# First layer's front: ScalarE normalises x for three of four groups, VectorE scales and shifts whole groups, the modulation weights come in two transfers, GpSimd adds the output biases later

## The chip, the cores and the metric

The kernel runs on all 8 cores of one Trainium2 chip. Every core runs the same program on its own inputs, and nothing is exchanged between them. The metric is device time in microseconds (us) of the slowest core. The engines are named as the profile names them: PE is TensorE, PEld its weight load, DVE is VectorE, ACT is ScalarE, POOL is GpSimd, SP is SyncE, which issues the transfers.

## The reference, cut to what matters

Two transformer layers with adaptive layer norms (the modulation). Each core holds one of the two batch entries, 2048 tokens of 128 features. The change is in the first lines of layer 0:

```python
mod = (_silu(L0_c) @ L0_wmod).reshape(2, 6, 1, -1)   # L0_wmod: 128 x 768
sa, ca, ga, sb, cb, gb = (mod[:, k] for k in range(6))
ga = (2 * (ga >= 0) - 1) * jnp.maximum(jnp.abs(ga), 0.25)
h = _layernorm(x) * (1 + ca) + sa                    # "a1", then modulated
x = x + ga * attn(h)                                 # attn begins with a second layer norm "a2"
...
def attn(x):                                         # the h of above
    x_norm = _layer_norm(x, ln1_w, ln1_b)            # "a2"
    Q, K = elu(x_norm @ q_w.T + q_b) + 1, elu(x_norm @ k_w.T + k_b) + 1
    V = x_norm @ v_w.T + v_b
    return x + (causal linear attention of Q, K, V) @ o_w.T + o_b   # then norm "b" and an MLP
```

After layer 0 come an expert layer over all tokens, layer 1 with softmax attention, and another expert layer.

## The kernel before, in words

The program is written for each engine by hand. Each engine runs its instructions in the order of the text, and semaphores tie the engines together. Nothing is scheduled by a planner.

The 2048 tokens are 16 tiles of 128, in 4 groups of 4 tiles. `X[:, gs(g), :]` is the x of group g, `H1` holds h of each group, `Z` the output of norm a2. Several names are parts of a large buffer, and the profile prints them by the buffer: `H1`, `XNT`, `QK`, `EXPS`, `RELU`, `ATS`, `KVS` and layer 0's `SIGNS` all appear as LATE; PSUM banks appear as pair.

Transfers: SP issues c, the modulation weights `WMOD` (384 KB), x of group 0 (256 KB), `FIRST` (the small weights of layer 0, 265.5 KB), x of groups 1 to 3, then larger ones.

The modulation: ACT takes the silu of c (L677), DVE spreads it (L918), PE multiplies it with `WMOD` (L1440, 512 columns, and L1441, 256 columns), ACT copies the six parts to `MOD` (L691 to L699); `s_mod` counts when SA and CA are there. POOL turns GA and GB into signed gates in four operations (`gates`, L588, L589, L592, L595).

A group's way through the front is then:

- DVE `first(g)`: statistics of x (L938, L947, L952). POOL `rsqrt("a1", g)`: RSTD by a power (L574).
- DVE `centred(g)` (L973), four instructions, one for each tile: (x - mean) * (1 + ca). DVE `shifted(g)` (L982), four instructions: times RSTD, plus sa; then the statistics of norm a2 (L938, L947, L951, L952).
- POOL `rsqrt("a2", g, True)`: RSTD (L574) and SHIFT = -mean * RSTD (L582). ACT `second(g)` (L682), four instructions: Z.
- PE `attention_input(g)` turns Z (L1456), ACT copies it to XNT (L715), PE `project(g)` makes Q, K (L1480) and V (L1488). ACT `features(g)` (L726) and DVE `valued(g)` (L997), `features(g)` (L1003).
- PE `turn_keys0(g)` (L1500), ACT `keys_by_token(g)` copies K to KTOK (L711), PE `kv_products(g)` (L1511), DVE `kv_states(g)` (L1020, L1023). PE `scores(g)` (L1523), DVE `masked(g)` (L1028). PE `attend(g)` (L1536, L1541), DVE `attended(g)` (L1036 to L1041) with the statistics of norm b.
- POOL `output_bias(g)` (L602) adds o_b to H1 once Z is made; `attended(g)` waits for it (`s_h1o`).

PE's order in the front is: attention_input(0), project(0), attention_input(1), the turned modulation parts (L1451), turn_keys0(0), scores(0), kv_products(0), project(1), attention_input(2), attend(0), scores(1), turn_keys0(1), project(2), three products whose result nobody reads (L1595), attention_input(3), and so on. `attention_input(2)` waits for `masked(0)` (`s_atm`), since it writes a bank that masked(0) reads, and likewise `attention_input(3)` for `masked(1)`.

Of the kernel before, what the change touches and what calls it, by code (L numbers as in the profile page):

```python
# [142 lines left out]
def build(nc, d, out):  # L143
    with ExitStack() as ctx:
# [1816 lines left out]
```

## Time and profile before

| what | value |
|---|---|
| median of 3 runs | 309.29 us (309.09 to 319.42) |
| the profiled execution's own time | 310.42 us |
| its span on the slowest core (core 5), first to last instruction | 308.7 us |
| spans of cores 0 to 7 | 305.8, 302.8, 307.5, 305.0, 304.4, 308.7, 305.4, 303.9 us |
| mean granted TensorE clock of cores 0 to 7 | 0.851, 0.906, 0.876, 0.882, 0.883, 0.869, 0.878, 0.872 |
| busy share on core 5 | PE 77%, DVE 67%, ACT 49%, POOL 29% |

The 1.7 us between 308.7 and 310.42 lie outside the first and last instruction. Times in rows are us from the start of the core's span. In a row of the timeline stand start, duration, engine, line, operation, output<-inputs, shapes, how many instructions it merges (x4), and in brackets how long the engine had been idle before it and what released it. Where instructions of one group merge, the duration is from the first start to the last end. A matmul of 32-bit data is recorded as two.

### The profile page before, as it was taken

The page shows a single profiled execution, that of the slowest core. Times are in us where ns is not written, and L with a number is a line of the kernel's source. Part 1 is how long each engine was busy: PE and PEld are TensorE (multiplying, and loading weights), DVE is VectorE, ACT ScalarE, POOL GpSimd, SP SyncE. Part 2 cuts the span into 40 slices and gives each one's busy share as a digit, 9 for nine tenths or more (in the row PEclk, how much of TensorE's full clock was granted, in tenths as well). Part 3 has the DMA queues.
Part 4 walks back from the last instruction along what each step waited for, and adds up shares of the span by engine and source line. Part 5 has one row for each costly group of instructions (what it writes and reads, how often), then busy time and mean ns, then how long its engine had stood idle before and what let it go on. Part 6 is the DMA issues. An engine that isn't in the chain of part 4 may idle for free.

```text
span 308.7 us, 4850 instructions; the slowest of 8 cores (302.8 to 308.7 us)
## 1 busy us (share of the span) xinstructions
PE 238.3 (77%) x1664; PEld 155.7 (50%) x1664; DVE 206.0 (67%) x641; ACT 152.7 (49%) x280; POOL 88.7 (29%) x103
## 2 busy tenths in 40 slices
PE   0539799999993388934866699786789999999983
PEld 0217556554440233834756533232457888777761
DVE  0899976488454530079794857879567777877773
ACT  2438166434544202003658779888525456545450
POOL 6259242634411050014320006767530000500000
PEclk9999699999998559975557758999977999999996
DMA  6999910006019940061000003445300430000001
GB/s 135 274 339 338 323 42 2 2 0 255 18 34 307 306 172 2 4 146 75 1 0 0 3 0 104 105 139 169 104 0 1 138 138 2 0 0 2 0 0 34
DMA packets 9287, 28.66 MB, mean 93 GB/s; under 512 B 1128, under 2 KB 3624, under 8 KB 8240
## 3 DMA queue, kind: packets, MB, share of 16 engines
q1 hardware_dynamic: 9264, 28.36, 29.2%
q8 instruction: 13, 0.21, 0.3%
q14 instruction: 10, 0.08, 0.1%
HBM read 28.08 MB, written 0.28 MB: 92 GB/s over the span
## 4 chain that ended last, share of the span: by engine, by line
PE 44%; DVE 32%; ACT 10%; issue 5%; DMA 4%; POOL 3%; DVEq 0%; SPq 0%; ACTq 0%
PE pair L1865 7%; PE pair L1556 5%; PE pair L1567 4%; DVE STATS L938 4%; PE pair L1876 4%; DVE PROB L1386 4%; PE pair L1677 3%; DVE PROB L1283 3%; ACT HPART L898 3%; DVE HPART L1380 2%; PE pair L1695 2%; PE pair L1796 2%; DVE MV L947 2%; ACT PROB L873 2%; DMA WMOD<-in_wmod 2%
## 5 line engine op out<-in xcount | busy, mean ns | idle before, releaser
L1865 PE MATMUL pair<-FTPART,WPART 128*128 128x512 f32 x192 | 50.9, 404 | 0.4 <-DVE RL L1337 0.4
L659 POOL TENSOR_TENSOR WPART<-WG,WPART 128x512 fp32r<-128x512 f32 x24 | 31.1, 1322 | 68.7 <-ACT WPART L909 36.4
L574 POOL TENSOR_TENSOR RSTD<-VAR,HALF 128x4 f32<-128x4 f32 x25 | 26.4, 1056 | 69.8 <-DVE VAR L952 69.7
L1865 PEld LDWEIGHTS pair<-FTPART,WPART 128*128 128x128 f32 x192 | 37.6, 196 | 8.7 <-issue 0.4
L898 ACT ACTIVATE HPART<-PROB 128x512 fp32r<-128x512 f32 x32 | 20.3, 634 | 32.8 <-DVE PROB L1386 32.8
L873 ACT ACTIVATE PROB<-pair 128x1024 f32<-128x1024 f32 x34 | 32.4, 1028 | 5.7 <-PE pair L1796 4.0
L1380 DVE TENSOR_TENSOR HPART<-PROB,HPART 128x512 fp32r<-128x512 f32 x32 | 23.3, 729 | 16.3 <-ACT HPART L898 15.4
L1876 PE MATMUL pair<-HPART,WPART 128*128 128x512 f32 x96 | 28.6, 407 | 3.7 <-DVE HPART L1380 3.7
L1283 DVE TENSOR_TENSOR PROB<-PROB,MASK 128x128 f32<-128x128 f32 (+1 forms) x34 | 22.1, 671 | 6.2 <-ACT PROB L873 6.2
L1796 PE MATMUL pair<-PROB,VQ 128*32 128x512 f32 (+15 forms) x256 | 19.7, 421 | 6.7 <-DVE PROB L1283 6.4
L1386 DVE TENSOR_TENSOR PROB<-pair,PROB 128x512 f32<-128x512 f32 x32 | 21.9, 684 | 2.6 <-PE pair L1865 2.5
L1876 PEld LDWEIGHTS pair<-HPART,WPART 128*128 128x128 f32 x96 | 17.7, 192 | 9.9 <-DVE HPART L1380 6.7
L903 ACT ACTIVATE PROB<-pair 128x512 f32<-128x512 f32 x32 | 18.7, 585 | 1.1 <-PE pair L1865 1.1
L682 ACT ACTIVATE ZA<-H,SHIFT,RSTD 128x128 f32<-128x128 f32 x16 | 6.6, 480 | 19.2 <-POOL SHIFT L582 19.2
L1556 PE MATMUL pair<-LATE,SECOND 128*128 128x512 f32 x32 | 15.4, 612 | 0.0
L1731 PE MATMUL pair<-WQKV,FT 128*128 128x128 f32 x32 | 11.1, 448 | 5.3 <-ACT FT L820 3.3
L1796 PEld LDWEIGHTS pair<-PROB,VQ 128*32 128x32 f32 x256 | 6.6, 111 | 17.0 <-DVE PROB L1283 11.0
L1567 PE MATMUL pair<-LATE,SECOND 128*128 128x512 f32 x32 | 14.4, 592 | 0.0
L739 ACT ACTIVATE LATE<-pair,FIRST 128x512 f32<-128x512 f32 x16 | 11.0, 687 | 5.9 <-PE pair L1556 5.7
L1781 PE MATMUL pair<-SCRATCH,KPAIR 64*128 64x512 bf16 (+15 forms) x128 | 12.8, 307 | 0.9 <-ACT PROB L873 0.9
L1456 PE MATMUL pair<-IDENT,Z 128*128 128x128 f32 x32 | 6.1, 325 | 8.4 <-ACT Z L682 6.2
L1717 PE MATMUL pair<-IDENT,ZA 128*128 128x128 f32 x16 | 4.4, 430 | 9.9 <-ACT ZA L682 9.9
(249 smaller groups left out, 452.4 us busy)
## 6 DMA issues: line engine op xcount, KB each, us to landing
W<-in_w SPq DMA_DIRECT2D x4, 2048.0 KB, 22.0
LATE<-in_w SPq DMA_DIRECT2D x4, 2048.0 KB, 12.3
WG<-in_wg SPq DMA_DIRECT2D x8, 256.0 KB, 2.8
WG<-in_wu SPq DMA_DIRECT2D x8, 256.0 KB, 3.3
WG<-in_wd SPq DMA_DIRECT2D x8, 256.0 KB, 3.8
VQ<-shares SPq DMA_DIRECT2D x8, 256.0 KB, 3.3
X<-in_x SPq DMA_DIRECT2D x4, 256.0 KB, 8.1
WMOD<-in_wmod SPq DMA_DIRECT2D x2, 384.0 KB, 18.1
```

What stands on the lines that cost most here:

```text
L574: rstd = pool.tensor_tensor(RSTD[:, g, :], VAR[:, g, :], HALF[:, :], ALU.pow)
L659: i = pool.tensor_tensor(WPART[1][:, m % RING, k, :], WG[:, m % 2, k, :], WPART[0][:, m % RING, k, :], ALU.subtract)
L873: act.activation(PROB[:, u % 4], PAIRS[u % 3][:, :, :], ACT.Exp, scale=SIM_SCALE).then_inc(s_p, 1)
L898: act.activation(HPART[0][:, k % HALVED, :], HS[:, k % HIDDEN, :], ACT.Copy).then_inc(s_hhi, 1)
L1283: dve.tensor_tensor(first, first, mask, ALU.mult).then_inc(s_pm, 1)
L1380: dve.tensor_tensor(HPART[1][:, k % HALVED, :], HS[:, k % HIDDEN, :], HPART[0][:, k % HALVED, :], ALU.subtract).then_inc(s_hlo, 1)
L1386: dve.tensor_tensor(HS[:, n % HIDDEN, :], up_bank(n), SILU[:, n % 2, :], ALU.mult).then_inc(s_hs, 1)
L1556: pe.matmul(BANK[2 + c % 2], F1W[:, P * c:P * (c + 1)], XNT[:, GW * g:GW * (g + 1)], start=True, stop=True).then_inc(s_f1, 1)
L1567: i = pe.matmul(ffn_bank(g), F2W[:, c, :], GH[:, g % 2, c, :], start=(c == 0), stop=(c == FC - 1))
L1796: i = pe.matmul(BANK[6 + q][32 * h:32 * (h + 1), GW - w:GW], VQ[:, kt, QH * q + h, :], PROB[:, u % 4, bank, at:at + w], start=(kt == 0), s ...
L1865: i = pe.matmul(bank, WPART[w][:, m % RING, k, P * c:P * (c + 1)], FTPART[f][:, :], start=(step == 0), stop=(step == 2))
L1876: i = pe.matmul(out_bank(m), WPART[w][:, m % RING, 2, P * c:P * (c + 1)], HPART[f][:, n % HALVED, :], start=(c + step == 0), stop=(c == FC ...
```

## The change

1. Transfers: `WMOD` comes in two parts. Columns 0 to 255 (SA and CA, 128 KB) come where the whole came, columns 256 to 767 (256 KB) behind x of group 0 and ahead of `FIRST`. PE makes three products of 256 columns in place of one of 512 and one of 256, and ACT waits for each in turn.
2. Groups 1 to 3: in place of `centred` and `shifted`, ACT normalises x into H1 (`first_norm(g)`, four instructions like those of `second(g)`), and DVE's new `modulated0(g)` multiplies the whole group by 1 + ca and adds sa in two instructions of 128x512, then takes the statistics of a2. For this POOL makes SHIFT for a1 too, and DVE NEGMEAN. Group 0 stays as it was. Both norms' power steps now share one semaphore, with a counter.
3. Orders: DVE takes `first(2)` before `modulated0(1)` and `first(3)` before `modulated0(2)`; `modulated0(3)` stands behind `features(1)`, where `shifted(3)` stood. On POOL `rsqrt("a1", 3)` comes ahead of the output biases, `output_bias(0)` waits for the first state of `kv_states(0)` (`s_kvs`), and `output_bias(1)` comes behind `joined(0)`.

```diff
             sp.dma_start(CT[:, :], d["c"]).then_inc(s_wm, 16)
-            sp.dma_start(WMOD[:, :], d["wmod0"]).then_inc(s_wm, 16)
+            sp.dma_start(WMOD[:, 0:2 * P], d["wmod0"][:, 0:2 * P]).then_inc(s_wm, 16)
...
                 if g == 0:
+                    sp.dma_start(WMOD[:, 2 * P:], d["wmod0"][:, 2 * P:]).then_inc(s_wmod1, 16)
                     sp.dma_start(FIRST[:, :], d["first"]).then_inc(s_w, 16)
...
             rsqrt("a1", 0)
-            rsqrt("a1", 1)
+            rsqrt("a1", 1, True)
             rsqrt("a2", 0, True)
-            rsqrt("a1", 2)
+            rsqrt("a1", 2, True)
             rsqrt("a2", 1, True)
             gates(MOD, 0)
             rsqrt("a2", 2, True)
+            rsqrt("a1", 3, True)
+            pool.wait_ge(s_kvs, 1)
             output_bias(0)
-            output_bias(1)
-            rsqrt("a1", 3)
             rsqrt("a2", 3, True)
             rsqrt("b", 0)
             joined(0)
+            output_bias(1)
             output_bias(2)
...
+            def first_norm(g):
+                normalise("a1", g, lambda t: X[:, t, :], lambda t: H1[:, t, :])
+
             modulation(MOD, 0)
             value_output()
+            first_norm(1)
             second(0)
             for g in range(GROUPS):
                 attention_input(g)
+                if g + 2 < GROUPS:
+                    first_norm(g + 2)
                 if g:
                     keys_by_token(g - 1)
                 if g + 1 < GROUPS:
...
+            def modulated0(g):
+
+                dve.wait_ge(LNS["a1"]["z"], g)
+                dve.wait_ge(s_mod, 1)
+                dve.tensor_tensor(H1[:, gs(g), :], H1[:, gs(g), :], across(MOD[:, CA, :]), ALU.mult).then_inc(s_centred, 1)
+                dve.wait_ge(s_centred, g + 1)
+                dve.tensor_tensor(H1[:, gs(g), :], H1[:, gs(g), :], across(MOD[:, SA, :]), ALU.add).then_inc(s_h1, 1)
+                dve.wait_ge(s_h1, g + 1)
+                stats("a2", g, h_at(g))
...
             first(1)
             shifted(0)
-            centred(1)
             first(2)
-            shifted(1)
-            centred(2)
-            shifted(2)
+            modulated0(1)
+            first(3)
+            modulated0(2)
             dve.wait_ge(s_voc, 1)
             valued(0)
             features(0)
-            first(3)
             columns()
             kv_states(0)
             masked(0)
-            centred(3)
             valued(1)
             features(1)
-            shifted(3)
+            modulated0(3)
             attended(0)
```

ACT, from the end of the value weights to the features of group 0 and on. LATE<-X is `first_norm`, Z<-LATE is `second`, LATE<-pair,FIRST of 128x512 is the copy to XNT, of 128x256 the features, KTOK is `keys_by_token(0)`. Before:

```order
L682 ACTIVATE Z<-LATE,SHIFT,RSTD 128x128 x4
L715 ACTIVATE LATE<-pair0,FIRST 128x512
L682 ACTIVATE Z<-LATE,SHIFT,RSTD 128x128 x4
L726 ACTIVATE LATE<-pair1,FIRST 128x256 x4
L715 ACTIVATE LATE<-pair0,FIRST 128x512
L711 ACTIVATE KTOK<-pair2 128x256
L682 ACTIVATE Z<-LATE,SHIFT,RSTD 128x128 x4
```

The same stretch of ACT now:

```order
L687 ACTIVATE LATE<-X,SHIFT,RSTD 128x128 x4
L687 ACTIVATE Z<-LATE,SHIFT,RSTD 128x128 x4
L722 ACTIVATE LATE<-pair0,FIRST 128x512
L687 ACTIVATE LATE<-X,SHIFT,RSTD 128x128 x4
L687 ACTIVATE Z<-LATE,SHIFT,RSTD 128x128 x4
L733 ACTIVATE LATE<-pair1,FIRST 128x256 x4
L722 ACTIVATE LATE<-pair0,FIRST 128x512
L687 ACTIVATE LATE<-X,SHIFT,RSTD 128x128 x4
L718 ACTIVATE KTOK<-pair2 128x256
L687 ACTIVATE Z<-LATE,SHIFT,RSTD 128x128 x4
```

Three times four instructions came in; the last of them, group 3's, stands ahead of `keys_by_token(0)` and of `second(2)`.

POOL, from the norm a2 of group 1 (s_var_a2) through the gates to the first output bias (its line reads FIRST). Before:

```order
L574 TENSOR_TENSOR RSTD<-VAR,HALF 128x4 [waits s_var_a2]
L582 TENSOR_TENSOR SHIFT<-NEGMEAN,RSTD 128x4 [waits s_pow_a2]
L588 TENSOR_SCALAR LATE<-MOD 128x256 [waits s_gates]
L589 TENSOR_SCALAR LATE<-LATE 128x256
L592 TENSOR_SCALAR LATE<-LATE 128x256 [waits s_sign]
L595 TENSOR_TENSOR MOD<-LATE 128x2x128 [waits s_sign]
L574 TENSOR_TENSOR RSTD<-VAR,HALF 128x4 [waits s_var_a2]
L582 TENSOR_TENSOR SHIFT<-NEGMEAN,RSTD 128x4 [waits s_pow_a2]
L602 TENSOR_TENSOR LATE<-LATE,FIRST 128x512 [waits s_w,s_z_a2]
```

The same stretch of POOL now:

```order
L578 TENSOR_TENSOR RSTD<-VAR,HALF 128x4 [waits s_var_a2]
L586 TENSOR_TENSOR SHIFT<-NEGMEAN,RSTD 128x4 [waits s_pow_a2]
L592 TENSOR_SCALAR LATE<-MOD 128x256 [waits s_gates]
L593 TENSOR_SCALAR LATE<-LATE 128x256
L596 TENSOR_SCALAR LATE<-LATE 128x256 [waits s_sign]
L599 TENSOR_TENSOR MOD<-LATE 128x2x128 [waits s_sign]
L578 TENSOR_TENSOR RSTD<-VAR,HALF 128x4 [waits s_var_a2]
L586 TENSOR_TENSOR SHIFT<-NEGMEAN,RSTD 128x4 [waits s_pow_a2]
L578 TENSOR_TENSOR RSTD<-VAR,HALF 128x4 [waits s_var_a1]
L586 TENSOR_TENSOR SHIFT<-NEGMEAN,RSTD 128x4 [waits s_pow_a2]
L606 TENSOR_TENSOR LATE<-LATE,FIRST 128x512 [waits s_w,s_z_a2,s_kvs]
```

The pair for a1 of group 3 (s_var_a1) now stands behind the gates and a2 of group 2, and the output bias waits for one thing more.

## Rows read from the trace of the kernel before

**Rows 1.** Windows, core 5: stretch, length, busy by engine, granted clock, DMA share, GB/s

```profile
35.00:40.00 5.00, 5.00 (x26) 3.48 (x27) 4.59 (x24) 0.99 (x3) 1.20 (x2) 0.50 0.82 282
...
70.00:80.00 10.00, 10.00 (x34) 4.95 (x33) 7.47 (x28) 5.65 (x8) 4.64 (x5) 1.00 0.55 211
```

**Rows 2.** Timeline, core 5, PE: kv_products(0), attention_input(2), attention_input(3)

```profile
28.23 0.67 PE L1511 MATMUL pair<-VX,KTOK 128*64 128x129 f32 x8
...
32.99 0.86 PE L1456 MATMUL pair<-IDENT,Z 128*128 128x128 f32 x4 [2.15 <-DVE LATE L1028]
...
43.96 0.60 PE L1456 MATMUL pair<-IDENT,Z 128*128 128x128 f32 x4
```

**Rows 3.** Timeline, core 2: first(1) on DVE, attention_input(2) and (3) on PE

```profile
10.87 0.87 DVE L938 BATCH_NORM_STATS2 STATS<-X 128x6 f32<-128x128 f32 x4
...
32.21 0.63 PE L1456 MATMUL pair<-IDENT,Z 128*128 128x128 f32 x4 [0.61 <-DVE LATE L1028]
...
40.99 0.63 PE L1456 MATMUL pair<-IDENT,Z 128*128 128x128 f32 x4 [0.73 <-DVE LATE L1028]
```

**Rows 4.** Timeline, core 5, ACT and DVE, 7 to 16 us

```profile
7.28 0.20 ACT L677 ACTIVATE CSIL<-CT 128x2 f32<-128x2 f32 x1 [5.19 <-DMA WMOD<-in_wmod]
...
10.58 1.14 DVE L973 SCALAR_TENSOR_TENSOR LATE<-X,MV,MOD 128x128 f32<-128x128 f32 x4 [0.81 <-ACT MOD L692]
...
11.64 0.86 DVE L938 BATCH_NORM_STATS2 STATS<-X 128x6 f32<-128x128 f32 x4
...
13.10 1.14 DVE L982 SCALAR_TENSOR_TENSOR LATE<-LATE,RSTD,MOD 128x128 f32<-128x128 f32 x4
...
15.81 0.16 DVE L952 TENSOR_SCALAR VAR<-MV 128x4 f32<-128x4 f32 x1
```

**Rows 5.** Timeline, core 0, DVE, the start of first(1)

```profile
10.71 0.87 DVE L938 BATCH_NORM_STATS2 STATS<-X 128x6 f32<-128x128 f32 x4 [0.36 <-DMA X<-in_x]
```

**Rows 6.** Line L522, core 5, the issue of x of group 1

```profile
L522 SPq DMA_DIRECT2D X<-in_x x1: 432/432/432, 2.7 to 2.7; - x1
...
DMA to landing us min/median/max: 7.0/7.0/7.0
```

**Rows 7.** Timeline, core 5, DVE, single operations of the front and one at 103.75 us

```profile
25.97 1.19 DVE L1003 SCALAR_TENSOR_TENSOR LATE<-LATE 128x512 f32<-128x512 f32 x1
...
28.46 1.20 DVE L952 TENSOR_SCALAR VAR<-MV 128x4 f32<-128x4 f32 x1
...
30.80 0.28 DVE L1020 COPY LATE<-pair 64x129 f32<-64x129 f32 x1
...
32.09 0.76 DVE L1028 TENSOR_TENSOR LATE<-pair,CAUSAL 128x256 f32<-128x256 f32 x2
...
40.88 0.75 DVE L1028 TENSOR_TENSOR LATE<-pair,CAUSAL 128x256 f32<-128x256 f32 x2
...
103.75 0.69 DVE L1138 TENSOR_TENSOR Z<-Z 128x512 f32<-128x512 f32 x1
```

**Rows 8.** Timeline, core 5, POOL, 16 to 31 us

```profile
16.05 1.04 POOL L574 TENSOR_TENSOR RSTD<-VAR,HALF 128x4 f32<-128x4 f32 x1 [1.73 <-DVE VAR L952]
17.24 0.20 POOL L582 TENSOR_TENSOR SHIFT<-NEGMEAN,RSTD 128x4 f32<-128x4 f32 x1
...
22.72 1.19 POOL L588 TENSOR_SCALAR LATE<-MOD 128x256 f32<-128x256 f32 x1
...
26.57 1.48 POOL L574 TENSOR_TENSOR RSTD<-VAR,HALF 128x4 f32<-128x4 f32 x1
...
28.35 2.51 POOL L602 TENSOR_TENSOR LATE<-LATE,FIRST 128x512 f32<-128x512 f32 x2
```

**Rows 9.** Timeline, core 5, ACT, 17 to 28 us

```profile
17.54 1.65 ACT L682 ACTIVATE Z<-LATE,SHIFT,RSTD 128x128 f32<-128x128 f32 x4 [4.02 <-POOL SHIFT L582]
20.39 0.78 ACT L715 ACTIVATE LATE<-pair,FIRST 128x512 f32<-128x512 f32 x1 [1.21 <-PE pair L1456]
...
27.69 0.38 ACT L711 ACTIVATE KTOK<-pair 128x256 f32<-128x256 f32 x1 [0.82 <-PE pair L1500]
```

More of the change, by code:

```diff
@@ L1 @@
+import itertools
 from contextlib import ExitStack
@@ L528, in _ @@
                 sp.dma_start(W1[:, e, :], d["w1"][:, e, :]).then_inc(s_w1, 16)
-            sp.wait_ge(s_modp, 2)
+            sp.wait_ge(s_modp, 3)
             sp.dma_start(WMOD[:, :], d["wmod1"]).then_inc(s_wmod1, 16)
@@ L570, in _ @@
             pool.memset(VQ[:, :, :, :], 0.0).then_inc(s_zero, 1)
+            powers = itertools.count(1)
             def rsqrt(ln, g, shifted=False):
@@ L577, in rsqrt @@
                     return
-                rstd.then_inc(LNS[ln]["pow"], 1)
-                pool.wait_ge(LNS[ln]["pow"], ln_count(ln, g))
+                rstd.then_inc(LNS["a2"]["pow"], 1)
+                pool.wait_ge(LNS["a2"]["pow"], next(powers))
                 apart(pool)
@@ L686, in modulation @@
             def modulation(MOD, layer):
-                row = lambda part: BANK[((2, 6), (6, 7))[layer][part // 4]][:, P * (part % 4):P * (part % 4 + 1)]
+                row = lambda part: (BANK[(2, 3, 6)[part // 2]][:, P * (part % 2):P * (part % 2 + 1)] if layer == 0 else
+                                    BANK[(6, 7)[part // 4]][:, P * (part % 4):P * (part % 4 + 1)])
                 size = SIGNS[layer][:, 2:4, :]
-                act.wait_ge(s_modp, 2 * layer + 1)
+                act.wait_ge(s_modp, (1, 4)[layer])
                 act.activation(MOD[:, SA, :], row(SA), ACT.Copy)
                 act.activation(MOD[:, CA, :], row(CA), ACT.Identity, bias=1.0).then_inc(s_mod, 1)
+                act.wait_ge(s_modp, (2, 4)[layer])
                 act.activation(MOD[:, GA, :], row(GA), ACT.Copy)
@@ L695, in modulation @@
                 act.activation(size[:, 0, :], row(GA), ACT.Abs)
-                act.wait_ge(s_modp, 2 * layer + 2)
+                act.wait_ge(s_modp, (3, 5)[layer])
                 act.activation(MOD[:, CB, :], row(CB), ACT.Identity, bias=1.0)
@@ L949, in moments @@
                 dve.wait_ge(s["stats"], 2 * ln_count(ln, g))
-                if ln in ("a2", "d2"):
+                if ln in ("a2", "d2") or ln == "a1" and g:
                     dve.tensor_scalar(NEGMEAN[:, g, :], MV[:, g, :, 0], -1.0, None, ALU.mult)
@@ L1435, in _ @@
             pe.wait_ge(s_const, 3)
-            pe.wait_ge(s_wm, 32)
             pe.wait_ge(s_crow, 2)
@@ L1441, in modulate @@
                 pe.matmul(banks[1][:, 0:2 * P], CROW[:, layer, :], WMOD[:, GW:6 * P], start=True, stop=True).then_inc(s_modp, 1)
-            modulate(0, (BANK[2], BANK[6]))
+            for n, bank in enumerate((BANK[2], BANK[3], BANK[6])):
+                if n == 0:
+                    pe.wait_ge(s_wm, 32)
+                else:
+                    pe.wait_ge(s_wmod1, 16)
+                pe.matmul(bank[:, 0:2 * P], CROW[:, 0, :], WMOD[:, 2 * P * n:2 * P * (n + 1)], start=True, stop=True).then_inc(s_modp, 1)
             pe.wait_ge(s_w, 16)
@@ L1642, in _ @@
             expert_input(2)
-            pe.wait_ge(s_wmod1, 16)
+            pe.wait_ge(s_wmod1, 32)
             pe.wait_ge(s_x2, GROUPS)
```

## The prediction, made before the change was run

> **What bounds the kernel now.** I first looked where the end is decided. PE is full from about 43 us to about 90 us on core 5, the slowest; the row of 70 to 80 us shows 10.00 of 10 us busy [rows 1], and behind it comes a rigid chain through the experts and layer 1. So a microsecond won or lost ahead of PE's full stretch comes out at the end almost whole, and the question is when PE can start attention_input(3), the last point in the front at which it waits. Everything the change touches lies ahead of that.
>
> Next I followed the front backwards by who released whom. On core 5 attention_input(2) starts at 32.99 us after 2.15 us idle, released by DVE's masked(0) [rows 2]; on core 2 it starts at 32.21 us after 0.61 us idle, by the same [rows 3]. DVE is the engine that works without a gap up to there. Its start is set by transfers: on core 5 centred(0) waits 0.81 us for SA and CA, which wait for WMOD, there at 7.28 us [rows 4]; on core 0 first(1) waits for its x until 10.71 us [rows 5].
>
> Last the clock. After its idle 2.15 us core 5 shows a granted clock of 0.50 from 35 to 40 us (1.2 instead of 2.4 GHz) [rows 1], and from attention_input(2) to (3) it takes 43.96 - 32.99 = 10.97 us [rows 2]. Core 2, which waited 0.61 us there, takes 40.99 - 32.21 = 8.78 us, 0.73 of it waiting for masked(1), so 8.05 us of PE work [rows 3]. The half clock costs PE 2.9 us there.
>
> I measure all from the start of first(1), t0: 11.64 us on core 5 [rows 4], 10.87 on core 2 [rows 3], 10.71 on core 0 [rows 5]. attention_input(2) stands at t0 + 21.35 on core 5 and t0 + 21.34 on core 2, attention_input(3) at t0 + 32.3 and t0 + 30.1.
>
> **The two transfers (t0).** WMOD's first third should land earlier than 7.28 us and its product takes half as long, so centred(0) no longer waits for it; x of group 0 has 256 KB less ahead. But x of group 1 has the same bytes ahead of it as before, and one more issue (about 0.5 us each). On core 5 it landed at 2.7 + 7.0 = 9.7 us [rows 6], so t0 falls from 11.64 to between 9.7 and 10.8; I take 10.0, since centred(0) (1.1 us) then ends about there: 1.6 us won. On core 0 t0 is already that landing: nothing won, up to 0.5 lost. Core 2 lies between, 0.2 won. This part helps the late cores and not the others.
>
> **DVE.** centred and shifted take 1.06 (11.64 - 10.58) and 1.24 us with the step to the next. modulated0 takes two operations of the size of the row at 103.75, 0.69 us each [rows 7], and a step of 0.1 behind each: 1.58. That is 0.7 us less for each of three groups, less 0.1 for NEGMEAN. With the statistics modulated0 takes 0.69 + 0.1 + 0.69 + (15.97 - 14.24) = 3.21 us to the end of VAR. The output biases ran from 28.35 to 30.86 [rows 8] and with them a VAR took 1.20 instead of 0.16 us [rows 4, 7]; that stall of 1.0 us goes. What is late next is not DVE, though:
>
> **ACT and POOL, step by step from t0** [rows 4, 7, 8, 9]:
> - VAR of a2(0): 15.97 - 11.64 + 0.08 = 4.41. Z starts 1.57 later (17.54 - 15.97): 5.98. The copy to XNT starts 2.85 behind that (20.39 - 17.54) and ends at 9.61. Only then comes first_norm(2), 1.65: 11.26.
> - DVE: first(1), shifted(0), first(2) (1.54), modulated0(1): VAR of a2(1) ends at 4.33 + 1.54 + 3.21 = 9.08. DVE does first(3) and waits for first_norm(2); modulated0(2) has its VAR at 11.36 + 3.21 = 14.57.
> - POOL: a power with SHIFT takes 1.39 (16.05 to 17.44). a2(1) is done at 10.55, the gates take 3.85 (22.72 to 26.57): 14.40. a2(2) 14.65 to 16.04. Only behind it a1(3): 17.43, though its VAR has been there since about 10.5.
> - ACT stands in first_norm(3) from then: 17.53 to 19.18. Behind it wait keys_by_token(0) (0.38, to 19.55), which could have gone at about 16.6, and second(2).
> - PE's kv_products(0), 0.67: 20.27. It stood at t0 + 16.6 (28.23 - 11.64) before. kv_states(0), 1.29 (32.09 - 30.80), and masked(0), 0.76: 22.42. attention_input(2) 0.14 behind: **t0 + 22.56, 1.2 us later than the 21.35 of before**.
>
> So the wait moved: from DVE's busy row to ACT's order, held by POOL's. modulated0(3), behind masked(0), gives 0.7 back: masked(1) starts 8.79 - 1.06 - 1.24 + 1.58 = 8.07 behind masked(0) (8.79 is 40.88 - 32.09), ends at 21.66 + 8.07 + 0.75 = 30.5, and PE's own 8.05 give 22.56 + 8.05 = 30.6. attention_input(3) thus stands at t0 + 30.6 at full clock, against 30.1 on core 2 and 32.3 on core 5 before.
>
> **PE's clock.** features(0) ends at about 14.57 + 1.3 = 15.9, and PE was at kv_products 1.07 behind its end before (28.23 - 27.16), so it is idle from about 17.0 to 19.6, 2.6 us. The one comparable idle stretch, 2.15 us, was followed by half clock on core 5, and 0.61 us on core 2 was not [rows 2, 3]. Now the low clock would meet project(1) too, and PE has no 0.7 us of waiting left to absorb it. Bounds: 0 (the clock stays), and 2.9 us (all of core 5's loss). I take about half, 1.4, since the core whose long idle is shown is one of eight.
>
> **What costs nothing.** ACT's 3 x 1.65 us otherwise: before first_norm(3) it has the idle 4.02 us ahead of second(0). If that cover were gone each would cost 1.65. output_bias(0) needs 1.3 us between the first kv state and attended(0), some 6 us later; output_bias(1) comes behind joined(0), and attended(1) waits for it; that is in PE's full stretch [rows 1], which should cover its 1.3 us (half of the 2.51 [rows 8]).
>
> **The sum.** Own time of the profiled execution 310.42 us, span 308.7. Core 5: t0 -1.6, attention_input(3) 30.6 + 1.4 - 32.3 = -0.3: about -1.9, span 306.8. Core 2 (span 307.5): -0.2 + 30.6 + 1.4 - 30.1 = +1.7, span 309.2; with the full 2.9 it is 310.7, with none 307.8. The slowest core is then one like core 2, and the span goes from 308.7 to 307.8 to 310.7, likeliest 309.2 to 310.7, about +1.2. Against the own time that is 311.6; the median of the runs shown, 309.29, is 1.1 us below it, so the forecast there is **310.5 us**.
>
> **A rule that speaks against it.** When POOL ran its two-input additions, a one-step DVE operation took 1.20 us, and L1003 (both inputs in SBUF) took 1.19 us, ending as the gates did, where its size takes 0.69 [rows 7]. The Trainium skill, "SBUF — State Buffer", section "Who interferes with whom", says that a DVE instruction with two SBUF inputs and a GpSimd instruction that reads SBUF exclude each other for a whole instruction. By it the two operations of modulated0(2) would each wait for the rest of a gate, and the sum would be rival 3's 312.3 or more; without it, it stays 310.5. The 1.19 us of L1003 agree with the rule.
>
> **Rivals.**
> 1. *The clock holds, or falls only on cores with slack.* For it: cores with a short idle kept it. Against: the new idle stretch is the longest of the front. Then -0.9 us in the span and up to -2 if t0 gains on all cores: 307.3 to 308.8, say 308.3.
> 2. *Clearly faster: the detour doesn't exist.* If POOL's a1(3) came ahead of the gates' end, kv_products would go at t0 + 16 and DVE's 2.8 us would count: 305.5 to 307. Against: POOL's order is fixed in the code, and nothing can pass the gates.
> 3. *Slower: DVE and POOL shut each other out.* modulated0(2)'s two operations meet the gates at t0 + 11.4 to 12.9. It decides if a whole-group operation waits as L1003 did: 0.5 us by that row, 1.0 by VAR's, twice, straight on the chain to a1(3); with the low clock +3 to +4.5: 312.3 to 313.8.
> 4. *x of group 1 lands no earlier, and later by the added issue:* +0.5 on every core; within my range.
>
> **Chances.** Forecast 0.52 (309.3 to 312); rival 1 0.25; rival 2 0.10; rival 3 0.13. The range from 307.2 to 312.7 leaves out most of rival 2 and half of rival 3. 2% is 6.2 us, about what a measurement of this kernel can tell from no change; only several things together reach it: faster 0.02, same 0.95, slower 0.03.
>
> **What the changed profile would show.** Centred(0) without a wait for MOD; first(1) at about 10 us on core 5 and unchanged on core 0; ACT's keys_by_token(0) starting where first_norm(3) ends, behind a wait for POOL's SHIFT of some 1 to 2 us; PE idle 2 to 3 us ahead of kv_products(0), ended by KTOK; kv_products(0) near t0 + 19.6 and attention_input(2) near t0 + 22.6; PE's clock at 0.5 for some us behind it. I am wrong if KTOK comes before t0 + 18, or if attention_input(3) stands before t0 + 30.

## The result, and the profile after

The changed kernel takes 311.41 us (median; 310.06 to 328.14) where the kernel before takes 309.09 us (307.02 to 322.84), 13 runs each (the high ends are executions in which one die ran slower; the ratio leaves those out). The ratio of the runs is **1.0078, 95% interval 1.0055 to 1.0101**: 2.4 us slower, more than the measurement's uncertainty and less than 2%. The forecast was 310.5 us, 1.2 us slower.

The two profiled executions alone would not tell this: 310.26 us after (span 308.5) and 310.42 us before (span 308.7). Single executions differ by as much as the change does, through where each core's first transfers land and how long its clock stays low. So the ratios below come from rounds of runs, and the profiles are read for distances within a core.

First the start of the front in the changed kernel. These are DVE's rows on core 5, then the row of first(1) on core 0, which answer to [rows 4, 5].

```profile
9.36 1.14 DVE L986 SCALAR_TENSOR_TENSOR LATE<-X,MV,MOD 128x128 f32<-128x128 f32 x4
11.39 0.87 DVE L951 BATCH_NORM_STATS2 STATS<-X 128x6 f32<-128x128 f32 x4 [0.89 <-DMA X<-in_x]
...
15.63 0.16 DVE L965 TENSOR_SCALAR VAR<-MV 128x4 f32<-128x4 f32 x1
```

```profile
11.15 0.87 DVE L951 BATCH_NORM_STATS2 STATS<-X 128x6 f32<-128x128 f32 x4 [1.00 <-DMA X<-in_x]
```

centred(0) has lost its wait for MOD, as the two transfers should bring about (9.36 instead of 10.58 us). But then VectorE waits 0.89 us for x of group 1. The query on that transfer's own line says why: it is issued at 3.2 us instead of 2.7 and takes 8.1 us to land instead of 7.0 [rows 6].

```profile
L523 SPq DMA_DIRECT2D X<-in_x x1: 432/432/432, 3.2 to 3.2; - x1
...
DMA to landing us min/median/max: 8.1/8.1/8.1
```

So t0, the start of first(1), is 11.39 us on core 5 (11.64 before) and 11.15 on core 0 (10.71 before); the mean of the eight cores is 10.87 against 11.00. Two executions can't tell such means apart, as the table of the experiments shows.

Then the detour. POOL's and ACT's timelines on core 5, 22 to 33 us, answer to [rows 8, 9].

```profile
22.07 1.09 POOL L592 TENSOR_SCALAR LATE<-MOD 128x256 f32<-128x256 f32 x1
23.13 0.85 POOL L593 TENSOR_SCALAR LATE<-LATE 128x256 f32<-128x256 f32 x1
...
25.14 0.72 POOL L599 TENSOR_TENSOR MOD<-LATE 128x256 f32<-128x256 f32 x1
26.04 1.04 POOL L578 TENSOR_TENSOR RSTD<-VAR,HALF 128x4 f32<-128x4 f32 x1 [0.18 <-DVE VAR L965]
27.22 0.20 POOL L586 TENSOR_TENSOR SHIFT<-NEGMEAN,RSTD 128x4 f32<-128x4 f32 x1
27.37 1.01 POOL L578 TENSOR_TENSOR RSTD<-VAR,HALF 128x4 f32<-128x4 f32 x1
28.52 0.20 POOL L586 TENSOR_TENSOR SHIFT<-NEGMEAN,RSTD 128x4 f32<-128x4 f32 x1
31.85 1.27 POOL L606 TENSOR_TENSOR LATE<-LATE,FIRST 128x512 f32<-128x512 f32 x1 [3.13 <-DVE LATE L1043]
```

```profile
28.81 1.65 ACT L687 ACTIVATE LATE<-X,SHIFT,RSTD 128x128 f32<-128x128 f32 x4 [2.68 <-POOL SHIFT L586]
30.37 0.36 ACT L718 ACTIVATE KTOK<-pair 128x256 f32<-128x256 f32 x1
```

ScalarE is idle for 2.68 us until POOL has the SHIFT of a1(3), the second one in the rows. It then does first_norm(3), and KTOK starts behind that at 30.37 us. PE's timeline on the same core (to [rows 2]):

```profile
27.21 0.44 PE L1524 MATMUL pair<-IDENT,LATE 128*128 128x128 f32 x2 [0.74 <-DVE LATE L1026]
...
30.78 0.66 PE L1535 MATMUL pair<-VX,KTOK 128*64 128x129 f32 x8 [2.49 <-ACT KTOK L718]
31.27 1.82 PE L1504 MATMUL pair<-LATE,FIRST 128*64 128x256 f32 x8
33.02 1.99 PE L1512 MATMUL pair<-VO,LATE 128*128 128x128 f32 x8
34.84 0.60 PE L1480 MATMUL pair<-IDENT,Z 128*128 128x128 f32 x4
...
39.13 1.16 PE L1512 MATMUL pair<-VO,LATE 128*128 128x128 f32 x8
...
43.30 0.63 PE L1480 MATMUL pair<-IDENT,Z 128*128 128x128 f32 x4 [0.43 <-DVE LATE L1051]
```

The keys were turned at 27.65 us, yet kv_products(0) starts at 30.78, 2.49 us idle, put down to KTOK. Behind it project(1) is slow: its second part takes 1.99 us where the same work takes 1.16 us at 39.13. The windows view shows the low clock there and in neither of the windows beside it (columns as in [rows 1]: PEclk, the granted clock, is the third number from the end; 0.50 is 1.2 GHz and 1.00 is 2.4 GHz):

```profile
25.00:30.00 5.00, 1.90 (x16) 1.06 (x14) 2.26 (x11) 2.32 (x7) 3.11 (x5) 1.00 0.99 341
30.00:35.00 5.00, 4.22 (x26) 3.11 (x27) 1.92 (x6) 3.84 (x11) 1.27 (x1) 0.66 1.02 319
35.00:40.00 5.00, 5.00 (x44) 3.81 (x42) 4.61 (x18) 1.16 (x2) 0.52 (x1) 1.00 0.70 254
```

The same windows cut to 1 us show a granted clock of 0.50 behind this idle stretch on all eight cores, for 2 to 5 whole windows. In the kernel before it came to 0.50 later, behind the wait for masked(0), on the five cores (0, 3, 4, 5 and 7) where that wait was 2.15 us, and not on the three where it was 0.35 to 0.62 us.

Last DVE on core 5. It waits 4.06 us for kv_products(0), in a stretch where it had worked without a gap before:

```profile
22.51 0.69 DVE L994 TENSOR_TENSOR LATE<-LATE,MOD 128x512 f32<-128x512 f32 x1 [0.30 <-ACT LATE L687]
23.24 0.83 DVE L996 TENSOR_TENSOR LATE<-LATE,MOD 128x512 f32<-128x512 f32 x1
...
31.49 0.28 DVE L1043 COPY LATE<-pair 64x129 f32<-64x129 f32 x1 [4.06 <-PE pair L1535]
...
32.78 0.76 DVE L1051 TENSOR_TENSOR LATE<-pair,CAUSAL 128x256 f32<-128x256 f32 x2
35.05 0.69 DVE L1020 TENSOR_TENSOR VX<-pair,VOB 128x512 f32<-128x512 f32 x1 [1.51 <-PE pair L1512]
```

### The profile page after: what moved, and what is told of

It reads as the page before. It is cut to its first block, busy times and chain, and to the rows that moved or that the text cites. A ratio compares the mean times of both kernels' runs of the same rounds, so it can differ in the third digit from the quotient of the medians.

```text
span 308.5 us, 4858 instructions; the slowest of 8 cores (304.7 to 308.5 us)
## 1 busy us (share of the span) xinstructions
PE 238.8 (77%) x1666; PEld 156.2 (51%) x1666; DVE 199.3 (65%) x626; ACT 157.3 (51%) x292; POOL 88.8 (29%) x106
## 4 chain that ended last, share of the span: by engine, by line
PE 42%; DVE 30%; ACT 15%; issue 6%; POOL 3%; DMA 3%; SPq 1%; DVEq 0%; ACTq 0%; POOLq 0%
PE pair L1889 6%; PE pair L1580 5%; PE pair L1591 4%; ACT PROB L886 4%; PE pair L1900 4%; DVE PROB L1406 4%; DVE STATS L951 4%; DVE PROB L1303 3%; PE pair L1701 3%; POOL RSTD L578 3%; PE pair L1820 3%; ACT HPART L911 3%; DMA X<-in_x 3%; DVE HPART L1400 2%; PE pair L1719 2%
## 5 line engine op out<-in xcount | busy, mean ns | idle before, releaser
L1303 DVE TENSOR_TENSOR PROB<-PROB,MASK 128x128 f32<-128x128 f32 (+1 forms) x34 | 19.7, 597 | 6.9 <-ACT PROB L886 6.7
L1755 PE MATMUL pair<-WQKV,FT 128*128 128x128 f32 x32 | 12.1, 481 | 5.3 <-ACT FT L833 3.3
L1805 PE MATMUL pair<-SCRATCH,KPAIR 64*128 64x512 bf16 (+15 forms) x128 | 12.1, 286 | 1.7 <-ACT PROB L886 1.6
L951 DVE BATCH_NORM_STATS2 STATS<-X 128x6 f32<-128x128 f32 x48 | 10.5, 281 | 3.5 <-DMA X<-in_x 2.6
L828 ACT ACTIVATE KQS<-NKQ 128x768 bf16<-128x768 f32 (+1 forms) x16 | 8.7, 592 | 6.4 <-DVE NKQ L1237 5.3
```

The lines of the kernel that those rows point to most:

```text
L1303: dve.tensor_tensor(first, first, mask, ALU.mult).then_inc(s_pm, 1)
```

## The experiments

All ratios of experiments are to the kernel before, on the same chip, five rounds each. This table takes from each kernel's profiled execution the mean over the eight cores of t0, of KTOK's and of attention_input(3)'s distance from t0, and of the two rows of project(1) added (PE L1504 and L1512 in the changed kernel; 1.03 + 1.16 = 2.19 us at full clock).

| kernel | t0 | KTOK | attention_input(3) | project(1) | ratio, interval |
|---|---|---|---|---|---|
| before | 11.00 | 16.19 | 30.92 | 2.32 | 1 |
| changed | 10.87 | 18.98 | 31.87 | 3.48 | 1.0078, 1.0055 to 1.0101 |
| e1_keys_first | 10.61 | 16.32 | 28.93 | 2.24 | 0.9959, 0.9931 to 0.9986 |
| e2_power_early | 10.62 | 17.51 | 30.73 | 3.07 | 1.0019, 0.9992 to 1.0046 |
| e3_x1_ahead | 8.84 | 19.45 | 32.70 | 3.80 | 1.0050, 1.0026 to 1.0073 |
| e4_two_products | 10.60 | 18.98 | 30.31 | 2.19 | 1.0021, 1.0003 to 1.0040 |
| e5_two_transfers | 10.47 | 16.20 | 30.76 | 2.31 | 0.9996, 0.9975 to 1.0017 |
| e6_bias_moved | 10.45 | 16.10 | 28.46 | 2.23 | 0.9945, 0.9925 to 0.9966 |
| e7_products_before | 10.46 | 16.14 | 30.17 | 2.26 | 0.9990, 0.9967 to 1.0012 |
| e8_combined | 8.91 | 16.50 | 29.26 | 2.42 | 0.9904, 0.9877 to 0.9931 |
| e9_no_scalar_norm | 9.11 | 16.19 | 28.79 | 2.34 | 0.9877, 0.9840 to 0.9914 |
| e10_biases_back | 10.66 | 21.44 | 34.56 | 3.57 | 1.0131, 1.0095 to 1.0167 |

The column of t0 says how far single executions can be trusted. The kernel before, e6 and e7 have the same transfers, and their means are 11.00, 10.45 and 10.46 us. A difference of 0.5 us between two such means shows nothing.

**e1: the order on ScalarE.**

```diff
-                if g + 2 < GROUPS:
-                    first_norm(g + 2)
+                if g == 0:
+                    first_norm(2)
                 if g:
                     keys_by_token(g - 1)
                 if g + 1 < GROUPS:
                     second(g + 1)
+                if g == 1:
+                    first_norm(3)
```

> The changed kernel with one thing moved: ScalarE does keys_by_token(0) and second(2) ahead of first_norm(3). In the changed kernel KTOK starts at 30.37 us on core 5, 2.7 us after the keys were turned, because ScalarE stands in first_norm(3). Theory (the detour over ScalarE's order): KTOK goes right behind the turned keys, at about 27.8 us; kv_products(0) at 28.2, and attention_input(2) at about t0 + 20 where the changed kernel has t0 + 23.4; PE's idle stretch ahead of kv_products(0) shrinks from 2.5 to under 1 us, so project(1) keeps the full clock (1.03 us where the changed kernel shows 1.8 to 1.9). Attention_input(3) comes 2.5 to 3.2 us earlier: about 308.5 us, faster than the kernel before by 1. Rival 1 (DVE and POOL exclude each other at the gates and biases, the order is not the cause): within 0.5 us of the changed kernel, 311. Rival 2 (the start t0 sets everything): the same as the changed kernel. Rival 3: first_norm(3), now last, makes modulated0(3) and masked(1) late instead: attention_input(2) gains 3 us, attention_input(3) 1 us or less.

308.28 us, ratio 0.9959. Its ACT and PE rows on core 2:

```profile
27.53 0.38 ACT L718 ACTIVATE KTOK<-pair 128x256 f32<-128x256 f32 x1 [1.50 <-PE pair L1526]
27.81 1.64 ACT L687 ACTIVATE Z<-LATE,SHIFT,RSTD 128x128 f32<-128x128 f32 x4
29.35 1.63 ACT L687 ACTIVATE LATE<-X,SHIFT,RSTD 128x128 f32<-128x128 f32 x4
```

```profile
28.07 0.67 PE L1537 MATMUL pair<-VX,KTOK 128*64 128x129 f32 x8
28.56 1.03 PE L1506 MATMUL pair<-LATE,FIRST 128*64 128x256 f32 x8
29.53 1.16 PE L1514 MATMUL pair<-VO,LATE 128*128 128x128 f32 x8
30.98 0.63 PE L1482 MATMUL pair<-IDENT,Z 128*128 128x128 f32 x4 [0.29 <-DVE LATE L1053]
```

KTOK now waits for PE and for nothing else, PE has no idle stretch ahead of kv_products(0), and project(1) runs at 1.03 and 1.16 us on seven of the eight cores. One line's place is worth 1.0078 - 0.9959 = 1.2%, 3.7 us: the detour is the cause, shown. The rivals of ports and of t0 fall, and so does rival 3: first_norm(3), now last, does not take the gain back.

**e2: the order on POOL.**

```diff
+            rsqrt("a1", 3, True)
             gates(MOD, 0)
             rsqrt("a2", 2, True)
-            rsqrt("a1", 3, True)
```

> The changed kernel with POOL's power and SHIFT of a1(3) ahead of the gates instead of behind a2(2). Theory (the detour begins in POOL's order): a1(3) is done at about t0 + 12.0, first_norm(3) runs right behind attention_input(1)'s copy; but the gates end 1.4 us later (t0 + 15.9), and PE's modulation columns and turned keys wait for them. KTOK at about t0 + 17.7 instead of 19.0, second(2) at t0 + 18.1: attention_input(2) some 1.2 us earlier, the time about 1 us below the changed kernel, 310.3. Rival (the order of POOL is no cause, the bound is ports or t0): no gain, or slower by the 1.4 us of the gates, 312 to 313.

310.32 us, ratio 1.0019, 1.8 us below the changed kernel. KTOK stands at t0 + 17.2 to 17.8 on all cores. The detour does begin in POOL's order; but the gates are late instead: PE waits 2.0 to 2.5 us for them on the eight cores, where it waited 0.8 us at most in the changed kernel. kv_products(0) takes 1.13 instead of 0.66 us on all eight cores, and project(1) 3.07 us in the mean. The granted clock was 0.50 on five of them. On the other three (1, 3 and 5) it stayed at 1.00 in the record, and yet their project(1) took 3.4 to 3.7 us and their attention_input(3) came latest, at t0 + 31.35 to 31.63. So a row at half pace doesn't always have a low granted clock beside it.

**e4: keep PE busy in the idle stretch.**

```diff
             scores(0)
+            pe.wait_ge(s_relu, 1)
+            for _ in range(2):
+                pe.matmul(BANK[2], IDENT[:, :], XNT[:, 0:GW], start=True, stop=True)
             kv_products(0)
```

> The changed kernel with two more products whose result nobody reads (identity by XNT of group 0, 512 columns, into bank 2) in PE's idle stretch ahead of kv_products(0): 1.0 us of work in 2.5 us of waiting. Nothing else moves. Theory (half clock behind the idle stretch costs 0.9 to 1.8 us on project(1), of which attention_input(3) shows about 1.3): project(1) takes 1.03 + 1.16 us again instead of 1.8 to 1.9 + 1.2 to 2.1, attention_input(2) stands at t0 + 22.4 to 22.6 behind masked(0), attention_input(3) at t0 + 30.6 to 31: about 1 us below the changed kernel, 310.4. Rival (DVE's chain sets attention_input(3) anyway, the clock only eats PE's slack): attention_input(2) gains, attention_input(3) and the time don't: 311.4.

310.26 us, ratio 1.0021. PE's rows on core 5, and the window of 30 to 35 us:

```profile
28.11 1.98 PE L1630 MATMUL pair<-LATE,IDENT 128*128 128x512 f32 x4
30.66 0.66 PE L1535 MATMUL pair<-VX,KTOK 128*64 128x129 f32 x8 [0.57 <-ACT KTOK L718]
31.16 1.03 PE L1504 MATMUL pair<-LATE,FIRST 128*64 128x256 f32 x8
32.12 1.16 PE L1512 MATMUL pair<-VO,LATE 128*128 128x128 f32 x8
33.57 0.63 PE L1480 MATMUL pair<-IDENT,Z 128*128 128x128 f32 x4 [0.29 <-DVE LATE L1051]
```

```profile
30.00:35.00 5.00, 4.13 (x36) 3.11 (x35) 3.49 (x9) 4.48 (x11) 1.28 (x1) 1.00 0.98 336
```

The products took 1.98 us, not the 1.0 I had written. KTOK comes no earlier (t0 + 18.98, as in the changed kernel), and yet all eight cores hold the full clock, attention_input(3) comes at t0 + 30.31 instead of 31.87, and the time falls by 0.57%, 1.8 us. So the detour's idle stretch costs this much again through the clock (1.8 us, uncertain by about 0.9 from the two intervals). It was on PE's path: DVE waited for PE there (1.51 us in the rows after).

**e3: x of group 1 earlier in the queue.**

```diff
-                if g == 0:
+                if g == 1:
                     sp.dma_start(WMOD[:, 2 * P:], ...).then_inc(s_wmod1, 16)
                     sp.dma_start(FIRST[:, :], d["first"]).then_inc(s_w, 16)
```

> The changed kernel with x of group 1 issued ahead of the second part of WMOD and of FIRST. In the changed kernel first(1) waits 0.9 to 1.5 us for that x on every core looked at (t0 11.39 on core 5, 11.15 on core 0), though centred(0) was done. Theory (t0 is the landing of x of group 1, and its place in the queue decides): first(1) starts where centred(0) ends, some 0.9 to 1.4 us earlier, and the whole front with it: about 1 us below the changed kernel, 310.4. The gates and the VO product come later by one transfer, which the idle ScalarE covers. Rival (all transfers share the same engines and the bytes ahead don't matter, or FIRST is then late): t0 falls by under 0.3 us, or first_norm(1) waits for VO; the time is that of the changed kernel.

310.31 us, ratio 1.0050, 0.9 us below the changed kernel, with overlapping intervals: that it is faster is likely and not shown. t0 falls by 2.0 us in the mean, more than expected, but attention_input(3) moves away from it by 0.8 us. ACT on core 0 shows by what:

```profile
12.17 0.32 ACT L711 ACTIVATE VBB<-FIRST 128x128 f32<-128x128 f32 x1
13.86 0.28 ACT L713 ACTIVATE VO<-pair 128x128 f32<-128x128 f32 x1 [1.37 <-PE pair L1471]
14.03 0.27 ACT L714 ACTIVATE VOB<-pair 128x128 f32<-128x128 f32 x1
14.19 1.64 ACT L687 ACTIVATE LATE<-X,SHIFT,RSTD 128x128 f32<-128x128 f32 x4
15.73 1.64 ACT L687 ACTIVATE Z<-LATE,SHIFT,RSTD 128x128 f32<-128x128 f32 x4
```

first_norm(1) and second(0) run without a wait behind the copies of the VO product, which wait 1.37 us for PE. Both sides were partly right: with x of group 1 ahead, first(1) starts where centred(0) ends, without a wait, and ScalarE then becomes late.

**e5: the two transfers alone**, in the kernel before (the parts of the diff on SyncE's block, modulation and PE's products).

> The kernel before with the first part of the change alone: WMOD in two transfers, its product in three. The prediction gave this 1.6 us on core 5 (t0 from 11.64 to 10.0 us). After the result the theory is that x of group 1 holds t0, not WMOD: in the changed kernel t0 is 10.3 to 11.4 us, mean 10.87, against 11.00 in the kernel before. So t0's mean moves by 0.2 us or less, centred(0) has no wait for MOD, first(1) waits 0.4 to 1.5 us for X, and the time stays within 0.5 us of the kernel before: 309.3. Rival (the prediction's own term): the late cores gain 1 us or more and the time falls to 308.3 or less. Rival 2: the added issue pushes all that comes behind it back, 309.8.

309.01 us, ratio 0.9996. t0 is 9.68 to 11.05 us, mean 10.47, on six of eight cores behind a wait of 0.7 to 1.8 us for X. Its mean moved by 0.5 us, more than my 0.2; but e6 and e7, whose transfers are those of the kernel before, have the same 10.45 and 10.46. So neither t0 nor the time shows a gain. The prediction's term for this part was wrong.

**e6: the moved biases alone**, in the kernel before.

```diff
-            output_bias(0)
-            output_bias(1)
             rsqrt("a1", 3)
+            pool.wait_ge(s_kvs, 1)
+            output_bias(0)
             rsqrt("a2", 3, True)
             rsqrt("b", 0)
             joined(0)
+            output_bias(1)
```

> The kernel before with the last part of the change alone: POOL's output_bias(0) behind the first kv state, output_bias(1) behind joined(0), the normalisation as it was. Theory (POOL's bias cost DVE 1.0 us by port contention, and DVE was the bound in the kernel before): the VAR of a1(3) takes 0.16 us again instead of 1.20, attention_input(2) starts at t0 + 20.4 instead of 21.35, with PE idle 1.2 us ahead of it instead of 2.15; the clock holds on more cores; about 1 us faster, 308.3 (more where the clock had fallen). Rival (POOL's bias now meets kv_states(0) and masked(0), which read PSUM, and holds these instead): no gain, 309.3. This is also what DVE's savings alone are worth in the kernel before, when ACT and POOL are not made to wait.

307.17 us, ratio 0.9945: 1.7 us faster, more than my 1.0. Here are the DVE rows of the kernel before on core 3 with POOL's biases, and then DVE's of e6 on the same core:

```profile
27.22 1.20 DVE L952 TENSOR_SCALAR VAR<-MV 128x4 f32<-128x4 f32 x1
...
28.51 1.13 DVE L993 TENSOR_TENSOR F2BG<-FIRST,MODC 128x1 f32<-128x1 f32 x1
```

```profile
27.11 2.51 POOL L602 TENSOR_TENSOR LATE<-LATE,FIRST 128x512 f32<-128x512 f32 x2
```

```profile
27.50 0.17 DVE L953 TENSOR_SCALAR VAR<-MV 128x4 f32<-128x4 f32 x1
...
27.77 0.19 DVE L994 TENSOR_TENSOR F2BG<-FIRST,MODC 128x1 f32<-128x1 f32 x1
...
28.30 0.95 DVE L1024 TENSOR_TENSOR LATE<-pair,LATE 64x129 f32<-64x129 f32 x3
```

Two small operations were held, not one: VAR by 1.20 - 0.17 = 1.03 us and F2BG by 1.13 - 0.19 = 0.94. The first ends at 28.42, when POOL's first addition of the two should be done (27.11 + 1.26), the second at 29.64, as the second addition does (29.62). attention_input(2) moves from t0 + 21.36 to t0 + 19.51 in the median of the cores. The kv_states behind them read one input from PSUM and are not held (0.95 us, as before), though the bias now runs beside them (28.73 to 30.00 us).

**e7: products in the kernel before.**

```diff
             project(1)
+            for _ in range(2):
+                pe.matmul(BANK[4], IDENT[:, :], XNT[:, 0:GW], start=True, stop=True)
             attention_input(2)
```

> The kernel before with two products whose result nobody reads (identity by XNT of group 0, 512 columns, into bank 4) between project(1) and attention_input(2), where PE waits 2.15 us on the cores with full clock in project(1) and 0.35 to 0.6 us on those where it had fallen earlier. Theory (the half clock behind an idle stretch of 2.15 us costs up to 2 us here too, on cores 4 and 5 of the profiled execution: 10.9 us from attention_input(2) to (3) against 8.8): no core shows the long 10.9 us; cores that had the short wait start attention_input(2) some 0.4 us later. The slowest core gains 1 to 2 us: 308 to 308.8. Rival (the length of that stretch comes from DVE, the clock is an accident of the profile): 309.3 to 309.7.

308.64 us, ratio 0.9990, interval 0.9967 to 1.0012: the rival. No core shows the 10.9 us any more and attention_input(3) stands at t0 + 30.12 to 30.36 everywhere, so the products do what they should (in the kernel before the granted clock was 0.50 on five of eight cores at that place, in e7 on none). But in the median of the kernel before the low clock is worth 0.3 us, and 1.0 us at the end of the interval, not the 1 to 2 us that the slowest core of its profile suggests. (The expected 308 to 308.8 holds the 308.64, but only since the kernel before stood at 308.98 beside it.)

**e10: the changed kernel without its last part.**

```diff
             rsqrt("a2", 2, True)
-            rsqrt("a1", 3, True)
-            pool.wait_ge(s_kvs, 1)
             output_bias(0)
+            output_bias(1)
+            rsqrt("a1", 3, True)
```

(The output_bias(1) behind joined(0) goes.)

> The changed kernel without its last part: POOL's output_bias(0) and (1) again ahead of a1(3), as in the kernel before. Theory (ScalarE's order makes the chain follow POOL's a1(3)): a1(3) comes 2.5 us later, first_norm(3) and KTOK with it; KTOK at t0 + 21.5 instead of 19.0, PE idle about 5 us ahead of kv_products(0), attention_input(2) 2.5 us later and attention_input(3) too: 313.5 to 314.3, some 4.7 us slower than the kernel before with ScalarE's normalisation and the transfers alone. Rival (POOL's order is not on the chain): 311 to 312, the changed kernel's time, plus at most the 1 us by which the biases slow VectorE.

313.46 us, ratio 1.0131. On every core KTOK stands at t0 + 21.4 and PE waits about 5 us for it; this is PE's row on core 5:

```profile
31.98 1.13 PE L1534 MATMUL pair<-VX,KTOK 128*64 128x129 f32 x8 [4.95 <-ACT KTOK L717]
```

Whatever POOL does ahead of a1(3) comes out at KTOK in full (2.46 us, where the two additions take 2.51). With e5 and e6 this gives the price of each part: the transfers 0 us, the biases -1.7 (alone) or, in the changed kernel, 1.0131 - 1.0078 = 0.53%, -1.6; ScalarE's normalisation with VectorE's new order 1.0131 - 0.9996 = 1.35%, +4.2 us. Such differences of two ratios are uncertain by about 1.3 us.

**e8: what e1 and e3 pointed to, together.** The order of e1, features(1) too ahead of first_norm(3), the queue of e3, and

```diff
                 act.activation(VBB[:, :], ...).then_inc(s_silu, 1)
+                first_norm(1)
                 act.wait_ge(s_vo, 1)
```

> The changed kernel with what e1 and e3 pointed to: ScalarE does keys_by_token(0), second(2), features(1) ahead of first_norm(3); x of group 1 is issued ahead of the second part of WMOD and of FIRST; and first_norm(1) stands between the copy to VBB and the copies from the VO product, so that it does not wait for that product as in e3 (1.4 us). Theory: t0 at 8.5 to 9.3 us as in e3, and attention_input(1) and KTOK follow it at the distances of e1 (KTOK t0 + 16.3), or up to 0.6 us more where ScalarE is held by FIRST; attention_input(3) at t0 + 28.3 (e1 had t0 + 28.87, of which DVE waited 1.03 us for features(1), of which 0.5 goes). Against e1 1.0 to 2.0 us less: 306.3 to 307.3. Rival (what is won at t0 is lost again at later landings or at ScalarE, as in e3): 308.3 or more.

306.15 us, ratio 0.9904. Five cores have attention_input(3) at t0 + 28.57 to 28.60; on cores 0, 1 and 2 it is 30.1 to 30.7. On cores 0 and 1 the granted clock was 0.50 from 27 to 29 and from 25 to 28 us; on core 2 it was 1.00 throughout, and kv_products(0) took 1.13 us all the same.

**e9: the same without ScalarE's normalisation.** The kernel before with the edits of e5 and e6 and the queue of e3.

> The kernel before with the moved biases of e6, the two transfers of e5, and x of group 1 ahead of the second part of WMOD and of FIRST as in e3 and e8, but with VectorE normalising all groups as before: no first_norm on ScalarE at all. It tells what ScalarE's normalisation is worth once the rest is done. In e6 attention_input(3) stands at t0 + 28.3 on the cores with full clock, in e8 at t0 + 28.6 to 28.9. Theory (the normalisation on ScalarE gives nothing back once the biases are moved, since the chain then goes over ScalarE and POOL): attention_input(3) at t0 + 28.3 with t0 at 8.5 to 9.5, the time 305.0 to 306.2, the same as e8's 306.15 or less. Rival (the 2 us that ScalarE takes from VectorE are worth something in the combination): e8 is faster by 1 us or more, this one at 307 or above. Rival 2 (VO's copies, now later, hold second(0) here too): t0 + 28.9 or more.

305.21 us, ratio 0.9877: the fastest kernel, 1.2% below the one before. Its interval overlaps that of e8, and the two did not run side by side, so a lead over e8 is not shown. No gain from ScalarE's normalisation is seen even in the better order, where e8 would have had to be ahead: at full pace attention_input(3) stands at t0 + 28.3 here and 28.6 in e8. t0 is 8.59 us on core 5, without a wait:

```profile
8.59 0.87 DVE L942 BATCH_NORM_STATS2 STATS<-X 128x6 f32<-128x128 f32 x4
```

## Why the prediction was right, and where it was not

The forecast of 310.5 us lies 0.9 us below the measured median, and the median lies within the range. The sign was right, and so was the mechanism, the detour over POOL's and ScalarE's order. The difference to before, +2.4, was twice the forecast +1.2, and the steps that missed are the gain in t0 and the base of the sum. By its steps:

- **t0: wrong in size.** "I take 10.0 ... 1.6 us won" on core 5; measured 11.39, 0.25 won. On core 5 x of group 1 was issued 0.5 us later and took 1.1 us longer to land, as my rival 4 had it. Over the kernels it is neither: the mean t0 is 10.64 us in the three with `WMOD` whole (before, e6, e7), and 10.64 in the six with it in two and x of group 1 behind it (changed, e1, e2, e4, e5, e10). e5 puts the whole part at nothing in the time as well.
- **ACT and POOL from t0: right.** Core 5, forecast and measured, from t0: VAR of a2(0) 4.41 and 4.40; the gates' end 14.40 and 14.47; SHIFT of a1(3) 17.43 and 17.33; KTOK's end 19.55 and 19.34; kv_products(0) starts 19.4; PE's idle stretch 2.6 and 2.49; masked(0)'s end 22.42 and 22.15 (the forecast's terms, 20.27 + 1.29 + 0.76, add up to 22.32, a slip of 0.1). e1 and e10 show the mechanism from both sides.
- **attention_input(2): t0 + 22.56 forecast, 23.15 to 24.02 measured.** I had set the chain at full clock up to there and the whole loss behind it. e4, where the clock holds, has 22.30. The low clock delays project(1) so far that attention_input(2) no longer waits for masked(0).
- **The clock: 1.4 us of bounds 0 to 2.9; measured 1.6 (31.87 - 30.31) in the profiles and 1.8 in the time (e4).** Rival 1, that it holds on cores with slack, falls: on all eight cores the granted clock was 0.50 behind the idle stretch, and the first part of project(1) took 1.76 to 1.93 us instead of 1.03. attention_input(3) came at t0 + 31.87 where the forecast had 30.6 + 1.4 = 32.0. That is partly luck. I had halved the bound because the core whose long idle stretch I showed was one of eight; but the low clock came on all eight, at about half the size, and in the kernel before it had come on all five cores with that stretch. And the short wait of core 2, which I read as a clock that held, came from slow rows ahead of it: its kv_products(0) took 1.13 us and the first part of project(1) 1.28, where core 5 had 0.67 and 1.03.
- **The sum: the base was wrong.** I took attention_input(3) of core 5 before at t0 + 32.3 as what the change would replace, so its 2.2 us of low clock counted as a gain that offset the loss. e7 puts this loss at 0.3 us in the median of runs (1.0 at most by its interval). Against a core at full clock, t0 + 30.1, the same terms give 30.6 + 1.4 - 30.1 = +1.9, and the profiles 31.87 - 30.1 = +1.8. The time moved by 2.4 us, with an interval of 1.7 to 3.1, so +1.8 fits it. Against the mean of the eight cores profiled before, t0 + 30.92, it would be +0.95, below the interval; so the base of 30.1 is what fits and what e7 supports, and where the rest of the 2.4 us lies stays open.
- **The biases: counted as 1.0 us, measured 1.9** at attention_input(2) in the kernel before (e6), 1.7 in the time. The second held operation, F2BG, stood in the trace and I passed over it. In the forecast it changed nothing, since the detour came later than DVE anyway.
- **Rival 3, ports: small.** modulated0(2)'s second operation took 0.83 instead of 0.69 us, and the power of a1(2) beside the first operation of modulated0(1) 1.38 instead of 1.04. The rule I had weighed (the Trainium skill, "SBUF — State Buffer", section "Who interferes with whom") agrees with F2BG in the rows under e6: both its inputs are in SBUF, and it ends when an addition of POOL ends. VAR has only one input and was held just as long, so two inputs are not what decides there. The rule does not fit the gates: L996 started 0.11 us behind a gate operation of 0.85 us (L593), and waiting for the end of that one would have made it 1.4 us; L994 ran inside another (L592) in its usual 0.69 us. I had also read L1003 of [rows 7] as "ending as the gates did"; it ended at 27.16 us, 0.55 us behind them (25.89 + 0.72 = 26.61 on core 5), so it would have had to wait and then run.
- **Rival 2, no detour:** e1 is the changed kernel without it (kv_products(0) at t0 + 16.8 on seven cores), 308.28 us, above the 305.5 to 307 I gave it. The order it named, a1(3) ahead of the gates, is e2: that alone gives 310.32 us.

Not settled: what slows PE on three cores in e8 and in e9 without an idle stretch as long as 2.5 us. On e9's cores 2, 4 and 7, kv_products(0) already takes 1.13 instead of 0.66 us, and the first part of project(1) 1.33 to 1.55 instead of 1.03, though the granted clock is 1.00 there in every window. PE's row of core 2, whose windows from 22 to 46 us all show 1.00:

```profile
25.95 1.13 PE L1519 MATMUL pair<-VX,KTOK 128*64 128x129 f32 x8
```

## What to carry to other kernels

Moving work to an idle engine also puts it into that engine's order: look at what stands behind the moved instruction there, and at what it waits for, before counting what the relieved engine gains. In this kernel an idle stretch of 2.5 us on TensorE cost 1.6 to 1.8 us again behind it, so an idle stretch is to be priced twice. When a forecast is set against the slowest core of one profile, ask first whether its loss is in the median: a pair of products that nobody reads, put into the idle stretch, tells it in one run.

## What was new about the hardware

- Two products of 512 columns in fp32, 1.98 us of work in an idle stretch, kept the granted clock at 1.00 on core 5 from 30 to 35 us where it had been 0.66, and project(1) at 2.19 us on all eight cores instead of 3.48 in the mean. In 1 us windows, the granted clock behind that idle stretch was 0.50 on eight of eight cores without them and 1.00 on eight of eight with them.
- A granted clock of 1.00 in the record does not mean full pace: on core 2 of e9 kv_products(0) took 1.13 us with 1.00 granted, where the same work takes 0.66 on core 0, and on cores 1, 3 and 5 of e2 project(1) took 3.4 to 3.7 us instead of 2.19 with 1.00 granted. The durations of known rows tell the pace, the granted clock alone doesn't.
- Operations of 4 elements and of 1 element per partition on DVE were held for 1.03 and 0.94 us by POOL's additions of 512 elements per partition, while those with one input in PSUM were not (0.95 us with and without).
- In one queue, two more transfers ahead of x of group 1 (WMOD's second part, 256 KB, and FIRST, 265.5 KB) made it usable at least 2.0 us later (t0 10.87 against 8.84 in the mean, the latter without a wait for it). These 521.5 KB in 2.0 us would be about 260 GB/s, an estimate; core 5 of the changed kernel moved 229 to 280 GB/s between 6 and 12 us. So here the bytes in front counted almost in full.
